# A Mamba-style scan with a routed expert layer on one core: routing works in its PSUM bank, an add moves to GpSimd, and silu is taken by tanh

## The edit

There are three parts. Routing takes exp(-score) in place in the PSUM bank `sc`, and keeps its scores, biased scores, half of its pair results, group scores and top indices in that bank, with a second copy of the biased scores (`scs`) and the other half of the pairs in SBUF; the bank is held until (10, 3). The sum of x and normalised y is taken by GpSimd instead of VectorE, a slot after ScalarE's normalisation, for all batches but the last. The gate of the shared expert is `Tanh` with scale 0.5 on ScalarE, followed by a new VectorE operation (tanh + 1) * g from PSUM, and the up product is multiplied by 0.5 as well. The turn of the mask and what follows it move by one slot.

```diff
-POST_LIGHT = {**{(7, j): ("x2T", j) for j in range(4)}, (9, 0): ("sc", 0), (11, 1): ("mT", 0), (12, 1): ("pos", 0)}
+POST_LIGHT = {**{(7, j): ("x2T", j) for j in range(4)}, (9, 0): ("sc", 0), (11, 2): ("mT", 0), (12, 1): ("pos", 0)}
...
-         "x2T": lambda i: (7, i), "lg": lambda i: (8, 3), "sc": lambda i: (9, 0), "mT": lambda i: (11, 2), "pos": lambda i: (12, 2),
-         "g": lambda i: (11 + 2 * i, 0), "u": lambda i: (12 + 2 * i, 0), "dn": lambda i: (18 + i, 3)}
+         "x2T": lambda i: (7, i), "lg": lambda i: (8, 3), "sc": lambda i: (10, 3), "mT": lambda i: (11, 3), "pos": lambda i: (12, 2),
+         "g": lambda i: (11 + 2 * i, 1 if i < 3 else 0), "u": lambda i: (12 + 2 * i, 0), "dn": lambda i: (18 + i, 3)}
...
-                    take(("sc", b, 0), score[:, :, :].rearrange("p a e -> p (a e)"), ps("sc", b, 0)[:, 0:TT * E],
-                         ACT.Exp, scale=-1.0)
+                    wait_full(act, "sc", b, 0)
+                    nc.scalar.activation(ps("sc", b, 0)[:, 0:TT * E], ps("sc", b, 0)[:, 0:TT * E], ACT.Exp, scale=-1.0).then_inc(sc_ready, 1)
...
                     i = (n - 11) // 2
                     if b + 2 < B:
                         act.wait_ge(delta_ready, 4 * (b + 2) + i + 1)
-                    take(("g", b, i), hs[:, i], ps("g", b, i), ACT.Silu)
+                    wait_full(act, "g", b, i)
+                    nc.scalar.activation(hs[:, i], ps("g", b, i), ACT.Tanh, scale=0.5).then_inc(tanh_ready, 1)
...
+            def hidden_gate(b, i):
+
+                dve.wait_ge(tanh_ready, ST * b + i + 1)
+                nc.vector.scalar_tensor_tensor(out=hs[:, i], in0=hs[:, i], scalar=1.0, in1=ps_misc[MISC["g", b, i][0]],
+                                               op0=ALU.add, op1=ALU.mult).then_inc(taken("g", b, i), 1)
+
             def hidden_up(b, i):
 
                 wait_taken(dve, "g", b, i)
                 ps = wait_full(dve, "u", b, i)
-                nc.vector.tensor_tensor(hs[:, i], hs[:, i], ps[:, :], ALU.mult).then_inc(taken("u", b, i), 1)
+                nc.vector.scalar_tensor_tensor(out=hs[:, i], in0=hs[:, i], scalar=0.5, in1=ps[:, :],
+                                               op0=ALU.mult, op1=ALU.mult).then_inc(taken("u", b, i), 1)
 
...
-                v = tile32(scb)
+                home = ps_misc[MISC["sc", b, 0][0]]
+                score = home[:, 0:TT * E].rearrange("p (a e) -> p a e", a=TT)
+                scb = home[:, TT * E:2 * TT * E].rearrange("p (a e) -> p a e", a=TT)
+                v = home[:, TT * E:2 * TT * E].rearrange("p (q m) -> p q m", m=EG)
+                vs = scs[:, :, :].rearrange("p a (g m) -> p (a g) m", m=EG)
+                pair = home[:, 2 * TT * E:2 * TT * E + 2 * TT * NG].rearrange("p (k q) -> p k q", k=2)
+                gs = home[:, 2 * TT * E + 2 * TT * NG:2 * TT * E + 3 * TT * NG]
+                topp = home[:, 2 * TT * E + 3 * TT * NG:2 * TT * E + 4 * TT * NG].rearrange("p (a k) -> p a k", a=TT)
                 if stage == 0:
+                    dve.wait_ge(sc_ready, b + 1)
+                elif stage == 18:
                     wait_taken(dve, "sc", b, 0)
...
                 elif stage == 2:
+                    nc.vector.tensor_tensor(scs[:, :, :], score[:, :, :], ebias[:, :].unsqueeze(1).to_broadcast([P, TT, E]), ALU.add)
                     step(nc.vector.tensor_tensor(scb[:, :, :], score[:, :, :], ebias[:, :].unsqueeze(1).to_broadcast([P, TT, E]), ALU.add))
                 elif stage == 3:
 
-                    nc.vector.tensor_tensor(pair[:, 0], v[:, :, 0], v[:, :, 1], ALU.max)
-                    nc.vector.tensor_tensor(pair[:, 1], v[:, :, 2], v[:, :, 3], ALU.max)
-                    nc.vector.tensor_tensor(pair[:, 2], v[:, :, 0], v[:, :, 1], ALU.add)
-                    step(nc.vector.tensor_tensor(pair[:, 3], v[:, :, 2], v[:, :, 3], ALU.add))
+                    nc.vector.tensor_tensor(pair[:, 0], v[:, :, 0], vs[:, :, 1], ALU.max)
+                    nc.vector.tensor_tensor(pairs[:, 0], v[:, :, 2], vs[:, :, 3], ALU.max)
+                    nc.vector.tensor_tensor(pair[:, 1], v[:, :, 0], vs[:, :, 1], ALU.add)
+                    step(nc.vector.tensor_tensor(pairs[:, 1], v[:, :, 2], vs[:, :, 3], ALU.add))
                 elif stage == 4:
-                    nc.vector.tensor_tensor(pair[:, 4], pair[:, 0], pair[:, 1], ALU.add)
-                    step(nc.vector.tensor_tensor(gs[:, :], pair[:, 2], pair[:, 3], ALU.max))
+                    nc.vector.tensor_tensor(pairs[:, 0], pair[:, 0], pairs[:, 0], ALU.add)
+                    step(nc.vector.tensor_tensor(gs, pair[:, 1], pairs[:, 1], ALU.max))
                 elif stage == 5:
-                    step(nc.vector.tensor_tensor(gs[:, :], gs[:, :], pair[:, 4], ALU.max))
+                    step(nc.vector.tensor_tensor(gs, gs, pairs[:, 0], ALU.max))
                 elif stage == 6:
...
-                    best8(2, lambda tt: gs[:, tt * NG:(tt + 1) * NG])
+                    step(nc.vector.tensor_copy(topp, top8i[:, :, :]))
                 elif stage == 9:
-                    step(nc.vector.tensor_tensor(geq[:, :, :, :], topf[:, :, 0:TKG].unsqueeze(3).to_broadcast([P, TT, TKG, NG]),
+                    step(nc.vector.tensor_tensor(geq[:, :, :, :], topp[:, :, 0:TKG].unsqueeze(3).to_broadcast([P, TT, TKG, NG]),
                         iota_e[:, 0:NG].unsqueeze(1).unsqueeze(1).to_broadcast([P, TT, TKG, NG]), ALU.is_equal))
...
-                    step(nc.vector.tensor_tensor(onehot[:, :, :, :], topf[:, :, 0:K].unsqueeze(3).to_broadcast([P, TT, K, E]),
+                    step(nc.vector.tensor_tensor(onehot[:, :, :, :], topp[:, :, 0:K].unsqueeze(3).to_broadcast([P, TT, K, E]),
                         iota_e[:, :].unsqueeze(1).unsqueeze(1).to_broadcast([P, TT, K, E]), ALU.is_equal))
                 elif stage == 17:
+                    nc.vector.tensor_copy(topf[:, :, 0:K], topp[:, :, 0:K])
                     nc.vector.tensor_reduce(mask[:, :, :], onehot[:, :, :, :].rearrange("p a k e -> p a e k"), AX_X, ALU.add).then_inc(mask_ready, 1)
-                    step(nc.vector.tensor_tensor(picked[:, :, :, :], onehot[:, :, :, :], score[:, :, :].unsqueeze(2).to_broadcast([P, TT, K, E]), ALU.mult))
+                    nc.vector.tensor_tensor(picked[:, :, :, :], onehot[:, :, :, :], score[:, :, :].unsqueeze(2).to_broadcast([P, TT, K, E]),
+                                            ALU.mult).then_inc(taken("sc", b, 0), 1)
                 elif stage == 18:
                     step(nc.vector.tensor_reduce(wsel[:, :, :], picked[:, :, :, :], AX_X, ALU.add))
...
-                add, of = {(3, 1): (0, None), (3, 2): (1, 0), (3, 3): (2, 1), (4, 0): (3, None), (4, 1): (None, 2),
+                add, of = {(3, 1): (0, None), (3, 2): (1, None), (3, 3): (2, 0), (4, 0): (3, 1), (4, 1): (None, 2),
                            (4, 2): (None, 3)}.get((n, j), (None, None))
-                if add is not None:
+                if add is not None and b == B - 1:
...
-                if (n, j) == (11, 2):
+                if (n, j) == (11, 3):
...
+                if (n, j) in ((11, 1), (13, 1), (15, 1), (17, 0)):
+                    hidden_gate(b, (n - 11) // 2)
...
+            def add_x(b, tt):
+                pool.wait_ge(yn_ready, 4 * b + tt + 1)
+                nc.gpsimd.tensor_tensor(xall[:, b, tt], xall[:, b, tt], y[:, b % 2, tt], ALU.add).then_inc(x1_ready, 1)
+
             def post(n, j, b):
+                if b < B - 1 and 0 <= 4 * n + j - 13 < TT:
+                    add_x(b, 4 * n + j - 13)
                 if (n, j) == (2, 2):
```

More of the change, by code:

```diff
@@ L134, in bank_turns @@
         k = min((k for k in banks if closed[k] < opens), key=lambda k: (emptied[k], k))
+        assert emptied[k] <= opens, (u, k)
         turns[u] = (k, count[k])
@@ L217, in sandwich @@
         shift = sb("shift", [P, B + 2, TT])
-        count, score, scb = sb("count", [E, L]), sb("score", [P, TT, E]), sb("scb", [P, TT, E])
-        pair, gs = sb("pair", [P, 5, TT * NG]), sb("gs", [P, TT * NG])
+        count, scs = sb("count", [E, L]), sb("scs", [P, TT, E])
+        pairs = sb("pairs", [P, 2, TT * NG])
         top8, top8i, topf = sb("top8", [P, TT, 8]), sb("top8i", [P, TT, 8], U32), sb("topf", [P, TT, 8])
@@ L263, in sandwich @@
         x2_stored = sem("x2_stored")
+        sc_ready, tanh_ready = sem("sc_ready"), sem("tanh_ready")
         mask_ready, dest_ready = sem("mask_ready"), sem("dest_ready")
@@ L788, in hidden_up @@
                 ps = wait_full(dve, "u", b, i)
-                nc.vector.tensor_tensor(hs[:, i], hs[:, i], ps[:, :], ALU.mult).then_inc(taken("u", b, i), 1)
+                nc.vector.scalar_tensor_tensor(out=hs[:, i], in0=hs[:, i], scalar=0.5, in1=ps[:, :],
+                                               op0=ALU.mult, op1=ALU.mult).then_inc(taken("u", b, i), 1)
             def best8(part, rows):
-                if part == 2:
-                    step(nc.vector.tensor_copy(topf[:, :, :], top8i[:, :, :]))
-                    return
```

(15 more changed lines are left out.)

## The computation

```python
x = x + _layernorm(attn(_layernorm(x)))        # attn: the scan
x = x + _layernorm(ffn(_layernorm(x)))         # ffn: routed and shared experts

# attn
delta = softplus(delta_raw @ W_dt.T + b_dt)
dA, dBx = exp(delta * A), (delta * x) * Bm     # for each of 16 states
h = dA_t * h + dBx_t                           # along the 512 tokens
y = sum over states of h * C, plus x * D_param

# routing, for each token: 32 experts in 8 groups of 4
scores = sigmoid(x @ router_w.T)
sc = scores + e_bias[None, :]
group_scores = lax.top_k(sc.reshape(T, 8, 4), 2)[0].sum(-1)
# the best 3 groups stay, others are masked to 0; of these the best 4 experts
topk_w = scores[topk_idx] / (sum + 1e-20) * 2.5

# shared expert
shared = silu(x @ shared_gate.T) * (x @ shared_up.T) @ shared_down.T
```

## Baseline

| what | value |
|---|---|
| median of three executions | 932.43 us |
| the profiled execution's own time | 935.78 us |
| span of its profile | 933.8 us |
| TensorE busy | 712.3 us (76%) |
| VectorE busy | 585.9 us (63%) |
| GpSimd busy | 534.8 us (57%) |
| ScalarE busy | 482.9 us (52%) |
| scans: 256, from 46.9 us to 578.9 us | 1189 to 1230 ns each |
| ScalarE's table loads at the lines of `exp_dA` and `take`, 40 to 660 us | 14 and 14, 1283 ns each |
| x + normalised y on VectorE | 16, from 670 to 3239 ns each |

### Profiler output for the unedited kernel

One profiled execution on the slowest core, in us unless ns is written; L12 is line 12 of the kernel. 1 busy time (PEld: TensorE's weight loads), 2 busy tenths in 40 slices (PEclk: granted clock), 3 DMA queues, 4 the chain that ended last, 5 costly groups with the idle time before them and its releaser, 6 DMA issues.

```text
span 933.8 us, 10569 instructions
## 1 busy us (share of the span) xinstructions
PE 712.3 (76%) x3296; PEld 429.8 (46%) x3296; DVE 585.9 (63%) x876; ACT 482.9 (52%) x767; POOL 534.8 (57%) x489
## 2 busy tenths in 40 slices
PE   3279667786599998579978779999788988878800
PEld 2154334352355544235435345444576766657600
DVE  5599899998988999998999998451000000000026
ACT  4789858896468879457658357431111211211114
POOL 3298699785669676768779546406234333333225
PEclk9679799998699999789989889999799989999865
DMA  9211001020000013001014100080397977887564
GB/s 314 81 35 65 27 36 51 30 91 24 23 23 23 24 55 117 23 23 35 1 49 133 34 0 1 35 326 1 82 311 227 313 239 269 262 300 227 138 193 183
DMA packets 40987, 103.22 MB, mean 111 GB/s; under 512 B 12496, under 2 KB 12496, under 8 KB 36848
## 3 DMA queue, kind: packets, MB, share of 16 engines
q1 hardware_dynamic: 33776, 92.18, 28.2%
q0 software_dynamic: 7168, 10.53, 5.6%
HBM read 84.35 MB, written 18.37 MB: 110 GB/s over the span
## 4 chain that ended last, share of the span: by engine, by line
DVE 24%; DMA 22%; PE 17%; ACT 15%; issue 14%; POOL 7%; POOLq 0%; DVEq 0%; ACTq 0%; SPq 0%
DMA ffn_rows<-arena,slots 19%; DVE arena L740 9%; PE ps_misc L413 5%; POOL arena L1001 3%; PE ps_ht L388 3%; DVE y L750 3%; ACT ps_dA L559 3%; PE ps_sum L465 2%; DVE stat L727 2%; DVE xall L896 2%; ACT arena L569 2%; PE ps_sum L508 2%; DMA arena<-x_rows,slots 1%; ACT nrm L577 1%; ACT L547 1%
## 5 line engine op out<-in xcount | busy, mean ns | idle before, releaser
L740 DVE TENSOR_TENSOR_SCAN arena<-ps_dA,arena 128x512 f32<-128x512 f32 x256 | 304.4, 1212 | 26.1 <-ACT ps_dA L559 20.1
L559 ACT ACTIVATE ps_dA<-arena,nA 128x512 f32<-128x512 f32 x256 | 176.1, 691 | 147.2 <-DVE arena L740 144.8
L388 PE MATMUL ps_ht<-ident,arena 128*128 128x128 f32 x1024 | 167.7, 290 | 92.9 <-DVE y L750 69.8
L388 PEld LDWEIGHTS ps_ht<-ident,arena 128*128 128x128 f32 x1024 | 124.7, 148 | 225.3 <-issue 115.1
L1001 POOL TENSOR_TENSOR arena<-xnT,arena 128x512 f32<-128x512 f32 x128 | 162.9, 1298 | 35.7 <-DVE xnT L781 19.7
L1001 POOL TENSOR_TENSOR arena<-arena 128x512 f32<-128x512 f32 x128 | 161.8, 1286 | 35.1 <-DVE arena L740 34.4
L953 DVE TENSOR_TENSOR arena<-arena,ps_sum 128x192 f32<-128x192 f32 x32 | 11.3, 354 | 231.7 <-ACT arena L672 231.7
L465 PE MATMUL ps_sum<-arena,ident 128*128 128x512 f32 x256 | 140.2, 631 | 0.0
L508 PE MATMUL ps_sum<-arena 128*128 128x96 f32 x1024 | 134.0, 295 | 0.0
L1065 POOL DMA_INDIRECT ffn_rows<-arena,slots x32 | 45.6, 1425 | 150.6 <-DMA ffn_rows<-arena,slots 75.6
L508 PEld LDWEIGHTS ps_sum<-arena 128*128 128x128 f32 x1024 | 131.2, 211 | 0.5 <-issue 0.5
(11 more groups left out here) (187 smaller groups left out, 837.3 us busy)
## 6 DMA issues: line engine op xcount, KB each, us to landing
arena<-in_wexp SPq DMA_DIRECT2D x32, 1536.0 KB, 8.3
arena<-b_rows SPq DMA_DIRECT2D x64, 256.0 KB, 3.2
xall<-in_x SPq DMA_DIRECT2D x4, 1024.0 KB, 7.1
x_rows<-nrm SPq DMA_DIRECT2D x4, 1024.0 KB, 5.1
ffn_rows<-shout SPq DMA_DIRECT2D x16, 256.0 KB, 2.1
arena<-ffn_rows SPq DMA_DIRECT2D x4, 1024.0 KB, 9.1
out<-arena SPq DMA_DIRECT2D x3, 1024.0 KB, 4.3
wsg<-in_sgT SPq DMA_DIRECT2D x1, 1024.0 KB, 12.2
```

The source lines that it names most:

```text
L388: last = nc.tensor.transpose(dst[0:src(j).shape[1], j * width:j * width + k], src(j), ident[0:k, 0:k])
L559: nc.scalar.activation(ps_dA[u % DA_RING], delta[b % 2][:, dt, :], ACT.Exp, scale=nA[:, dt, n:n + 1]).then_inc(dA_ready, 1)
L740: nc.vector.tensor_tensor_scan(h[:, s % 2, dt], ps_dA[u % DA_RING], dbx[:, s % 2, dt, :], 0.0, ALU.mult, ALU.add).then_inc(h_ready, 1)
```

## Forecast, written ahead of the run

VectorE was taken to set the pace in the slots, with TensorE full as well where the shared expert's products run. Sums 14 + routing 18 + table loads 2 - gates 2 - GpSimd 2 = 30 us, so 902 us, between 888 and 916.

## On the chip

Change in run time: -3.4%.

The kernel with the change takes 899.27 us, the median of four (895.41 to 900.75), against 931.57 us before (927.09 to 933.04). The ratio is 0.9655, with a 95% interval of 0.9607 to 0.9702. The profiled execution took 900.55 us, with a span of 898.6 us. The forecast was 902 us, between 888 and 916.

A forecast was written before the change was run, and what follows sets the result against it.

The forecast's parts named there:

- Routing, 18 us forecast: Routing's VectorE operations on two SBUF operands stop waiting for GpSimd: 20 us, less 2 for extra copy and second bias add.
- ten waits of half a microsecond: Some ten routing operations per batch each lose about half a microsecond to GpSimd at SBUF, 20 us over four batches.
- The sums of x and normalised y on GpSimd, 14 us less 2 forecast: Twelve of sixteen sums leave VectorE, counted as 14 us gained; 2 charged for GpSimd's delayed multiplications by B.
- The 18 us: VectorE time freed by moving twelve of sixteen sums, at 1490 ns each, about 18 us before offsets.
- two offsets: Against the sums' gain: TensorE full in one of three batches, so 14 us counted; GpSimd's delayed multiplications, 2 us.
- Silu by tanh and a gate operation, 2 us less 2 forecast: Shared expert's gate: vanished table loads gain perhaps 2 of 20.1 us of scan waits; new gate operations cost 2.
- TensorE is full where the products run: In the shared expert's product slots TensorE is busy 20.00 of 20 us, so vanished table loads buy little, perhaps 2 us.
- The gate operation, 2 us forecast: New VectorE operation of 669 ns, sixteen times, falling where TensorE is full; charged 2 us.
- The way to the other side: Banks held longer cost TensorE 2 us sixteen times while GpSimd's sums hold up scans: 936 us; slower chance 0.04.

## Looking back

### Why the prediction was right in its total, and which of its terms were not

**The main cause.** (A slot holds one scan; below, n counts groups of four slots within a batch, from 0 to 15, and batches count from 0.) The kernel went from 931.57 to 899.27 us mostly because routing's operations on VectorE stopped waiting for GpSimd. With routing alone put back into SBUF, the kernel took 915.01 us, and the stretch from the first scan to the last grew from 497.8 to 519.7 us, 21.9 of the 34.2 us that the whole change brought there. In that run routing's operations on VectorE (without those that find the best eight) took 16.7, 16.7 and 15.1 us in the first three batches and 7.7 in the last, where GpSimd has no product to do; with the change they take 8.5 to 8.7 in all four. Single operations of the run with routing in SBUF show that it is GpSimd and no other engine: of three equal pair operations in a row, the one that started just ahead of a product took 0.21 us, the one that started 0.08 us into it 1.29 us, and the one after its end 0.20 us. The page "SBUF — State Buffer" of the Trainium skill (Who interferes with whom) says that a VectorE operation with two SBUF inputs contends with a GpSimd operation that reads SBUF, while one with a single SBUF input, outside the modes that use both ports, does not; the trace agrees with 199 ns for the pair operation with one operand in PSUM against 755 before.

**Routing, 18 us forecast, 21.9 measured.** The mechanism was right, its size was made up of two errors. I counted ten waits of half a microsecond in each of four batches, 20 us. In the run with routing in SBUF the waits were 9.0, 9.0 and 7.4 us and none in the last batch, which has no products beside it: 25.4 us, most single ones near 1 us, a little less than a product's 1.27. Against them stands the work that the change added, about 0.8 us per batch and not 0.5. Of the third batch's 7.4 us, 4.6 are of an operation that I hadn't counted, the add of 1 to the scores with one operand in SBUF, which took 4860 ns once and 193 twice.

**The sums of x and normalised y on GpSimd, 14 us less 2 forecast, 5.5 measured.** With these sums back on VectorE the stretch of scans grew by only 5.5 us. The 18 us were the mean of all sixteen sums times twelve; the twelve that moved took 21.1 us before, and the four that stayed 2.7. I named two offsets, TensorE in one batch and GpSimd's delay, and gave them 6 us in all. Of the 21.1 us, 15.6 were not gained. In batch 3 the four slots of n = 3 gained 8.2 us and n = 4 and 5 gave 4.8 back: GpSimd has there a product and a sum in each slot and a scatter of the slot table in each second one, 6.14 us for two slots. With four of these scatters per batch moved to other slots n = 4 fell from 11.83 to 8.02 us. In batch 2 it stayed at 11.75, with VectorE waiting for TensorE's turns; TensorE, which has the down products and the next batch's front there, was busy for all of 22 us. The prediction had that for one batch.

**Silu by tanh and a gate operation, 2 us less 2 forecast, 9.2 measured.** This is the term with the largest miss. The step that failed is that TensorE is full where the products run, so that the vanished table loads buy little. With Silu back and no gate operation the scans took 9.2 us more, with Silu and the gate operation kept 12.0 more. I had read TensorE's 20.00 of 20 us from 280 to 300 us as a bound for the whole stage. But in the four slots just before, which took 7.62 us, TensorE waited 0.87 us for a scan, and over 260 to 280 us it was busy for 19.13 us. The order of the waits was the other way round: a pair of table loads on ScalarE held up a scan by 1.75 us, at six places, n = 13 and n = 15 of three batches, and the scan held up TensorE. ScalarE could not hide the loads, since it has only two buffers to be ahead with. Without the loads these waits are gone and the four slots take 6.37 us. TensorE needs 6.9 us for four slots in a steady run; that bound is real, but the kernel reaches it only at n = 15, where four slots took 7.62 us before and 6.82 after, and at n = 0 of the next batch, 6.37 before and 6.91 after. The slots of n = 13 and n = 15 give 5.3 of the 9.2 us, and those of n = 0 take 1.1 back. The page "ScalarE: Activation LUTs" of the Trainium skill (Table sets: the hidden batching unit) puts exp and tanh into one set; the trace agrees: ScalarE makes no load at its tanh line. With `Silu` in its place, between 40 and 640 us, it made 13 loads at that line and 14 at the scan's exponential, 1283 ns each, where the kernel with the change makes four.

**The gate operation, 2 us forecast, 2.8 measured beside the loads.** The two runs with Silu, without and with the gate operations, differ by 2.8 us, 2.6 of them at n = 1 of batches 2 and 3. At n = 13 and 15 they agree to 0.02 us, since the operation fills time in which VectorE waits for ScalarE's loads. What sixteen operations of 680 ns cost in the kernel without loads no run shows; the 9.2 us are the worth of both together.

**The sum.** 14 + 18 + 2 - 2 - 2 made 30 us, and 32.3 were measured in whole time. Undone one at a time the parts are worth 5.5, 21.9 and 9.2 us, 36.6 together, and all at once 34.2. Most of the difference of 2.4 us is at n = 9 of batch 3, which takes 14.96 us with routing alone in SBUF, 12.90 before and 9.50 after. It is the add of 1 to the scores, 4860 ns in the one and 2797 in the other: the waits depend on what GpSimd is just doing. The total was near by luck: the sums, forecast at 12 us net, fell short by 6.5, routing and silu with its gate, forecast at 18 us net, brought 13.1 more.

**The way to the other side**, 936 us by waits of TensorE for PSUM banks that are held longer, did not come. They are held longer, and TensorE waited 7.9 us for routing's picked weights in all. But with routing in SBUF, where that bank is emptied at once, the slots in which TensorE needs it (n = 10 and 11 of batch 2) took 24.14 us, and 23.86 with the change, so this wait didn't reach the scans in these slots.

### What to carry to other kernels

Where GpSimd works through SBUF beside VectorE, look at one group of small VectorE operations at a time, and compare their durations with the same line in a stage without GpSimd: the sum of the differences is about what one operand in PSUM is worth (25.4 us of waits here, 21.9 us of time). Look at single durations, since a mean of 1749 ns can be 193, 193 and 4860. Before moving an operation from VectorE to GpSimd, add up all that GpSimd has in those very slots, its DMA issues too; here, with the sums left on VectorE, moving four scatters per batch by a few slots brought 6.5 us, and the sums' own move 5.5. A busy share of 100% over one stretch does not make an engine the bound of the stage: look for its waits in the whole stage and just ahead of the stretch, and count its time for a fixed piece of work, here 6.9 us for four slots against a pace of 7.62.

### What had not been expected of the hardware

- A VectorE operation can wait for several GpSimd operations in a row: a sum of 0.68 us took 3.22 us, with two products of GpSimd (2.50 us together) inside it, and an add of a constant that takes 0.19 us elsewhere took 4.86 us, with four products beside it, the first of which had started 0.14 us earlier. By the recorded times they did not get their turn between the products. The small pair operations did, one after each product.
- Waits depend on GpSimd's backlog more than on its busy time. With the same operations on both engines and only four scatters per batch in other slots, VectorE's sums went from 1098 ns in the median and 3219 at most to 678 and 1264, the stretch of scans from 503.3 to 496.8 us and the kernel from 905.68 to 895.80 us.
- An add of a constant with a single SBUF operand, 128 by 128, took 193 ns when it started 0.1 us ahead of a product of GpSimd, 4860 when it started within a row of products, and 227 with none; a reciprocal of the same size took 933 to 935 beside products or not, and 953 in the last batch. The page "SBUF — State Buffer" of the Trainium skill (Who interferes with whom) lists `tensor_scalar` among the operations that can use both ports and so contend with GpSimd, and the trace agrees for the add.
- ScalarE's table load costs its 1.28 us and nothing more: with Silu back, the activation ahead of one load ends at 264.14 us, the load runs from 264.15 to 265.43, and the activation behind it starts at 265.45.
